# Last block's down-products ahead of the next group's loads, zeros written at once, and a new common order in a two-layer graph and expert kernel

## The edit

The late down-products and store of a group's last block are put into the list before the next group's first loads, where they stood behind the next block's first half. All three slot buffers are filled with zeros together, after the eighth expert weight; before, two were filled after the third and the last one behind the first group's scatters. The second group's preparation comes ahead of the LSTM weights in the main stream. In the first layer the second layernorm's scale is now part of the normalisation, so that one wide operation splits a chunk where four did; the logits are divided by that scale afterwards. `ORDER` is another string with the same streams.

```diff
-ORDER = ("............................z.....z....x..xx.xx.z.xzz.z.zxxxx......xx.xx.x.x.xxx..x..x..x.x...xx..x."
+ORDER = ("...................z........z...........xxx.x.xx.x....x...xx..xx.xxxx.xx..xxx..z..xxz...x.xxzzzxz..x"
...
-    steps = [("A",)] + prep(0) + [("W",)]
-    for i in range(1, NL0):
+    steps = [("A",)] + prep(0) + prep(1) + [("W",)]
+    for i in range(2, NL0):
         steps += prep(i)
...
             if half % 2 == 0:
+                if late is not None:
+                    plan.append(("D", late))
+                    late = None
                 if n in FIRST:
                     plan.append(("L", FIRST.index(n)))
                 plan.append(("Ua", n))
...
-        if late is not None and (half % 2 == 1 if mark == "x" else mark in "kvy"):
+        if late is not None and mark in "kvy":
             plan.append(("D", late))
             late = None
...
-            pool.wait_ge(weights_high, 3)
+            pool.wait_ge(weights_high, E)
...
-            fill_slots(0)
-            fill_slots(1)
+            for i in range(BUFFERS):
+                fill_slots(i)
...
-                if inst < BUFFERS - 2 and t0 + 4 == end:
-                    fill_slots(inst + 2)
...
-                        pe.wait_ge(slots_ready, 1)
+                        pe.wait_ge(slots_ready, 2)
...
-                act.activation(lxT[q % 2][:, 0:4 * P], bank(q % 2), ACT.Copy, scale=SC).then_inc(router_high, 1)
-                v, x4 = lnh[t0 // 4], lnx[:, q % 4 * 4:q % 4 * 4 + 4, :]
-                if l == 0:
-                    for t in range(4):
-                        z = t0 - first + t
-                        last = act.activation(v[:, t, 0:D], x4[:, t, :], ACT.Copy, scale=stat[:, 7, z:z + 1])
-                else:
-                    last = act.activation(v[:, :, 0:D], x4, ACT.Copy, scale=SC)
+                act.activation(lxT[q % 2][:, 0:4 * P], bank(q % 2), ACT.Copy).then_inc(router_high, 1)
+                last = act.activation(lnh[t0 // 4][:, :, 0:D], lnx[:, q % 4 * 4:q % 4 * 4 + 4, :], ACT.Copy)
                 last.then_inc(tokens_high, 1)
...
-                stt(z(1), z(0), -1.0, prstd[:, 0, 0:nt], ALU.mult, ALU.mult).then_inc(deviations_ready, 1)
                 if l == 0:
                     link(tt(z(7), root_in[:, 0, 0:nt], prstd[:, 0, 0:nt], ALU.mult))
-                    stt(z(7), z(7), SC, prstd[:, 1, 0:nt], ALU.mult, ALU.mult).then_inc(second_norm_ready, 1)
+                    link(stt(z(7), z(7), SC, prstd[:, 1, 0:nt], ALU.mult, ALU.mult))
+                    link(tt(z(5), z(7), prstd[:, 0, 0:nt], ALU.mult))
+                    mark(dve.reciprocal(z(6), z(7)))
+                else:
+                    mark(ts(z(5), prstd[:, 0, 0:nt], SC, None, ALU.mult))
+                    ch.wait()
+                stt(z(1), z(0), -1.0, z(5), ALU.mult, ALU.mult).then_inc(deviations_ready, 1)
...
-                v, x4 = lnh[t0 // 4], lnx[:, q % 4 * 4:q % 4 * 4 + 4, :]
-                if l == 0:
-                    if t0 == first:
-                        dve.wait_ge(second_norm_ready, inst + 1)
-                    for t in range(4):
-                        z = t0 - first + t
-                        last = stt(v[:, t, D:2 * D], x4[:, t, :], stat[:, 7, z:z + 1], v[:, t, 0:D],
-                                   ALU.mult, ALU.subtract)
-                else:
-                    last = stt(v[:, :, D:2 * D], x4, SC, v[:, :, 0:D], ALU.mult, ALU.subtract)
+                v = lnh[t0 // 4]
+                last = tt(v[:, :, D:2 * D], lnx[:, q % 4 * 4:q % 4 * 4 + 4, :], v[:, :, 0:D], ALU.subtract)
                 last.then_inc(tokens_low, 1)
...
-                link(stt(L, sm, UNSC, mid(brb[:, l, :], nt), ALU.mult, ALU.add))
+                if l == 0:
+                    link(tt(sm, sm, bc(stat[:, 6, 0:nt], E), ALU.mult))
+                link(stt(L, sm, 1.0 / SC if l == 0 else UNSC, mid(brb[:, l, :], nt), ALU.mult, ALU.add))
```

More of the change, by code:

```diff
@@ L97, in leave @@
         self.base, self.k, self.i = self.base + self.per * count, 0, None
-ORDER = ("............................z.....z....x..xx.xx.z.xzz.z.zxxxx......xx.xx.x.x.xxx..x..x..x.x...xx..x."
[L101 to L108, removed]
+ORDER = ("...................z........z...........xxx.x.xx.x....x...xx..xx.xxxx.xx..xxx..z..xxz...x.xxzzzxz..x"
+         ".xx.....y......xxyxxxxxxxxxkxxxxx.xxzxzxxxxxxxxxxxxxx.xxzkxxxxsxx.x..x.x.xxx..x.xxxxxxzzzzxxxxxzx.xx"
+         ".y..x.yxxx..xkx..xx..xxxyy..xkx.x.sxx.x.yx..xx.x..k..k.x..xx..xx..xs.x.xx..x..x..xx.y.x..x..xx..xx.x"
+         "....k.x..xx..xxx..k..xx....x..xxx..x..xx..xxsx.x.xx..xxx.....x......x.....x..x.x.xxzx......zx..xx.z."
+         "xzx....y.....vy.k....k.v.s..vv..vzzyvy...vvy.kxxx..x..xx..kx.x.xx..kx..x..xxx..x..x..xyyxs.x.xx.x..k"
+         "...xx..x..xx..k..xxx..ys.x.x..xx..x..x..x..xx..x..x...........x...x...xxx.zx.zxz.....xxk..x..xx..xzs"
+         ".x.xx..x..x.z.zxx..y....xxyx..xy.x....k.x..xx..xxkx...x.xxx..x..xx..xxx..x..x..xy..xxyyx.xx.x..x...x"
+         "....x.x..x.x.xxxxxxxxxxxxzzzxzxxxxxxxkxxxxxxxkxxkxxxyyyyyxxxxxxxxxxxxxxxxxkxxxxxxxxkxxkxxkxxxxxyxxxx"
+         "kxxky.ykkykykk")
 def main_steps():
@@ L384, in graph_moe_kernel @@
         deviations_ready = sem("deviations_ready")
-        second_norm_ready = sem("second_norm_ready")
         tokens_high = sem("tokens_high")
@@ L1114, in normalise_tokens @@
                     last = act.activation(lnx[:, q % 4 * 4 + t, :], xt[:, t0 + t, :], ACT.Identity,
-                                          bias=stat[:, 1, z:z + 1], scale=prstd[:, 0, z:z + 1])
+                                          bias=stat[:, 1, z:z + 1], scale=stat[:, 5, z:z + 1])
                 last.then_inc(tokens_normed_act, 1)
@@ L1120, in split_tokens @@
                 t0 = 4 * (q - l * NCH)
-                if t0 == first:
-                    if l == 0:
-                        act.wait_ge(second_norm_ready, inst + 1)
-                    else:
-                        for i, (_, a, b) in enumerate(GROUPS[0:NL0]):
-                            if a < end and b > first:
-                                act.wait_ge(scattered[i], 16 * (b - a) * TOP_K)
+                if t0 == first and l > 0:
+                    for i, (_, a, b) in enumerate(GROUPS[0:NL0]):
+                        if a < end and b > first:
+                            act.wait_ge(scattered[i], 16 * (b - a) * TOP_K)
                 act.wait_ge(tokens_turned, q + 1)
@@ L1494, in normalise_tokens @@
                     z = t0 - first + t
-                    last = ts(lnx[:, q % 4 * 4 + t, :], xt[:, t0 + t, :], stat[:, 0, z:z + 1], prstd[:, 0, z:z + 1],
+                    last = ts(lnx[:, q % 4 * 4 + t, :], xt[:, t0 + t, :], stat[:, 0, z:z + 1], stat[:, 5, z:z + 1],
                               ALU.subtract, ALU.mult)
@@ L1502, in split_tokens @@
                 dve.wait_ge(router_high, q + 1)
-                stt(lxT[q % 2][:, 4 * P:8 * P], bank(q % 2), SC, lxT[q % 2][:, 0:4 * P], ALU.mult, ALU.subtract)\
+                tt(lxT[q % 2][:, 4 * P:8 * P], bank(q % 2), lxT[q % 2][:, 0:4 * P], ALU.subtract)\
                     .then_inc(router_low, 1)
                 dve.wait_ge(tokens_high, q + 1)
-                v, x4 = lnh[t0 // 4], lnx[:, q % 4 * 4:q % 4 * 4 + 4, :]
-                if l == 0:
-                    if t0 == first:
-                        dve.wait_ge(second_norm_ready, inst + 1)
-                    for t in range(4):
-                        z = t0 - first + t
-                        last = stt(v[:, t, D:2 * D], x4[:, t, :], stat[:, 7, z:z + 1], v[:, t, 0:D],
-                                   ALU.mult, ALU.subtract)
-                else:
-                    last = stt(v[:, :, D:2 * D], x4, SC, v[:, :, 0:D], ALU.mult, ALU.subtract)
+                v = lnh[t0 // 4]
+                last = tt(v[:, :, D:2 * D], lnx[:, q % 4 * 4:q % 4 * 4 + 4, :], v[:, :, 0:D], ALU.subtract)
                 last.then_inc(tokens_low, 1)
```

## What the kernel has to compute

```python
x = x + _L0_gnn_ref(_layernorm(x), adj, ...)   # A_hat x, W1, batchnorm, relu, W2, batchnorm
x = x + _L0_ffn_ref(_layernorm(x), ...)        # router, softmax, top 2; layernorm again; W1, gelu, W2
x = x + _L1_gnn_ref(_layernorm(x), adj, ...)   # relu(adj (x Wg0)), relu(adj (h Wg1)), LSTMs for p = 1..4
x = x + _L1_ffn_ref(_layernorm(x), ...)        # top 2 of the logits, softmax; W1, gelu, W2
```

## The kernel as it stood

| what | value |
|---|---|
| time, median of 3 (lowest to highest) | 1289.23 us (1289.14 to 1291.54) |
| profiled execution, its own time | 1292.49 us |
| span of the profile | 1290.7 us |
| TensorE busy | 1053.7 us, 82% |
| VectorE busy | 747.2 us, 58% |
| ScalarE busy | 703.8 us, 55% |
| GpSimd busy | 534.6 us, 41% |

### One profiled run, no edit

One profiled execution on the slowest core, in us unless ns is written; L12 is line 12 of the kernel. 1 busy time (PEld: TensorE's weight loads), 2 busy tenths in 40 slices (PEclk: granted clock), 3 DMA queues, 4 the chain that ended last, 5 costly groups with the idle time before them and its releaser, 6 DMA issues. The chain is left out here.

```text
span 1290.7 us, 25066 instructions
## 1 busy us (share of the span) xinstructions
PE 1053.7 (82%) x7641; PEld 845.9 (66%) x7641; DVE 747.2 (58%) x2155; ACT 703.8 (55%) x1563; POOL 534.6 (41%) x592
## 2 busy tenths in 40 slices
PE   6889358978999799899897589898698899898940
PEld 4653346867988668678764457777566768797940
DVE  7857787645234656467846755676945467622232
ACT  3756464843566456566654456565556466544410
POOL 2400165767743730000077774000076662276555
PEclk9989558989999899999898898999799999998985
DMA  6640263343444321112225232111122234356632
GB/s 166 214 145 0 65 197 86 103 111 101 115 93 78 77 56 42 28 43 46 51 67 167 84 84 67 29 46 42 32 77 66 76 84 87 73 138 139 137 96 75
DMA packets 180120, 112.45 MB, mean 87 GB/s; under 512 B 105898, under 2 KB 162432, under 8 KB 180000
## 3 DMA queue, kind: packets, MB, share of 16 engines
q1 hardware_dynamic: 159488, 65.06, 20.5%
q0 software_dynamic: 20512, 45.84, 12.4%
HBM read 33.11 MB, written 55.44 MB: 69 GB/s over the span
## 5 line engine op out<-in xcount | busy, mean ns | idle before, releaser
L676 POOL DMA_INDIRECT arena<-slots_out,slot x256 | 248.6, 971 | 155.9 <-issue 97.8
L661 POOL DMA_INDIRECT slots_in<-hid,slot x208 | 204.4, 982 | 252.8 <-DVE slot L1582 189.3
L1206 ACT ACTIVATE hid<-ps,bsum 128x256 f32<-128x256 f32 (+2 forms) x312 | 155.8, 565 | 129.3 <-PE ps L946 88.2
L854 PE MATMUL ps<-hid,W1h 128*128 128x256 f16 x680 | 192.2, 283 | 16.2 <-DMA hid<-slots_in 15.2
L855 PE MATMUL ps<-hid,W1h 128*128 128x256 f16 x680 | 192.2, 283 | 0.0
L1159 ACT ACTIVATE arena<-ps,eb 128x256 f32<-128x256 f32 x340 | 136.8, 474 | 101.2 <-PE ps L856 97.5
L856 PE MATMUL ps<-hid,W1l 128*128 128x256 f16 x680 | 191.9, 282 | 0.0
L1159 ACT ACTIVATE hid<-ps,eb 128x256 f32<-128x256 f32 x340 | 136.5, 473 | 97.7 <-PE ps L856 93.6
L870 PE MATMUL ps<-W,arena 128*128 x1360 | 170.6, 280 | 9.6 <-DVE hid L1604 9.6
L1604 DVE TENSOR_TENSOR hid<-ps,eb 128x256 f32<-128x256 f32 x170 | 72.1, 424 | 182.1 <-PE ps L870 167.1
L661 POOL DMA_INDIRECT slots_in<-arena,slot x48 | 46.4, 966 | 304.6 <-DVE slot L1582 290.9
(11 more groups left out here) (251 smaller groups left out, 1863.1 us busy)
## 6 DMA issues: line engine op xcount, KB each, us to landing
slots_out<-hid SPq DMA_DIRECT2D x170, 128.0 KB
slots_in<-zero POOLq DMA_DIRECT2D x45, 256.0 KB, 6.1
arena<-in_L_ffn_W SPq DMA_DIRECT2D x16, 256.0 KB, 3.1
arena<-slots_out,slot POOLq DMA_INDIRECT x256
out<-x_tok SPq DMA_DIRECT2D x16, 256.0 KB
slots_in<-hid,slot POOLq DMA_INDIRECT x208, 2.3
hid<-slots_in SPq DMA_TRANSPOSE x170
eb<-in_L_ffn_b SPq DMA_DIRECT2D x2, 512.0 KB, 11.8
```

Source lines behind the costliest of these rows:

```text
L661: pool.indirect_dma_start(slots_in[b], bass.IndirectOffsetOnAxis(ap=slot[:, l, k, t:t + 1], axis=0), lnh[t // 4][:, t % 4, :], None).then_ ...
L676: pool.indirect_dma_start(ygat[:, t % (4 * RINGC), k, :], None, slots_out[inst], bass.IndirectOffsetOnAxis(ap=slot[:, l, k, t:t + 1], axis ...
L854: mm(o, wh, b[:, 0:BLK], start=True, stop=False)
L1206: act.activation(gate[:, gt, 0:w], ps[:, gt, 0:w], ACT.Tanh, scale=(1.0 if gt == 2 else 0.5) / (SC * HSC), bias=bsum[:, (p - 1) * 4 + gt:( ...
```

## On the chip

The edit saved 0.89% of the run time.

The changed kernel takes 1281.56 us (median of 7, 1278.5 to 1284.19) against 1291.54 us for the kernel before (median of 7); the ratio is 0.9911, with a 95% interval from 0.989 to 0.9932. That is 11.5 us less (0.0089 x 1291.54), between 8.8 and 14.2 us; the two medians lie 10.0 us apart. The profiled execution took 1279.73 us, its span is 1278.0 us.

A forecast was written before the change was run, and what follows sets the result against it. The prediction took VectorE's chain from the first group's slots to the second's as the path, not TensorE. Its terms, -6.5 - 2 + 2 - 2, gave some 9 us gained: 1280 us, range 1270 to 1290 us.

The forecast's parts named there:

- the zeros: Early zeros now follow the last expert weight and no longer share queues with the weight loads: an estimated 2 us gained.
- the path to the second group's slots: VectorE's chain from the first group's slots to the second's: scatters should start about 6.5 us earlier.
- given back: LSTM turns on TensorE move into the first group's blocks and take back about 2 us of the gain.
- the boundaries: Six group boundaries: late down-products (1.8 us) fill waits, some loads stand behind a store; 2 us gained over all.
- The wide split: First layer: one 512-wide operation replaces four splits of 1.14 us, priced at its neighbour's 0.69 us; 2.7 us over six chunks.
- The moved LSTM weights: Seven low halves of the LSTM weights leave VectorE's chain between the two groups' slots: 4.3 us less.
- TensorE's wait of 7.4 us at the second group's first load: Start of the second group, load behind its 48 scatters: most of the 7.4 us was to go.
- The chain that the forecast read near 1162 us: Boundary where scatters are long done: loads now stand behind a store, with 2.44 us of load behind it.
- The adverse case, loads behind the late store: Loads behind the store cost 3 us at each of four boundaries, LSTM units another 3; about 1295 us; slower 0.13.

## Looking back

### Why the prediction was nearly right in the time and off in the parts

The forecast was 1280 us with 9 us gained; the kernel took 1281.56 us, 11.5 us less by the ratio of 0.9911 (0.989 to 0.9932), 10.0 us by the medians. The main cause is one that the forecast had at a third of its size: the zeros no longer go out beside the expert weight loads. With that edit alone the kernel took 0.9941 of the time before (1285.97 us), and with it undone in the changed kernel the ratio was 0.9955 (1290.0 us) instead of 0.9911.

That the total came out so near is in part luck. The zeros gave 4.3 us more than forecast and the path to the second group's slots 1.5 us more; against that, 1 to 3 us more were given back than forecast (an estimate, below), and the 2 us for the boundaries do not show. The forecast was also counted from 1289.23 us, and the kernel before took 1291.54 us in the runs beside the changed one.

- **Zeros, forecast 2 us, measured 6.3 us: this is the step that failed.** The forecast took the early zeros to cost what the sharing of queues with the weight loads costs, and no row stood behind its 2 us. What the trace shows is a stall with a tail: one weight load landed only after 8.2 us, where the median without the zeros is 2.6 us, TensorE waited 3.62 us for it, its granted clock in the 6 us around the wait was 0.63, and two steps behind the wait took twice their time (1.84 for 0.95 us, 3.76 for 1.98 us). The end of the first graph layer moved from 130.0 to 123.7 us, to 124.1 us with the zeros alone, and back to 130.1 us with them put back in the changed kernel, where the last buffer's zeros cost another 2.8 us beside the first group's block loads (42.6 instead of 39.8 us between the two groups' slots). The long stop between two stretches at full clock was there to be seen in the kernel before, in the waits of the graph layer ("PE ps L791 <- DMA arena<-in_L_ffn_W: 3.6, 1, 3.6").
- **The zeros stay out of the way later.** The forecast feared nothing there, and rightly: the fill of all three buffers started at 82.9 us, its last issue was at 108.0 us, and the first scatters came only after the slots at 146.93 us.
- **The path to the second group's slots, forecast 6.5 us, measured 8.0 us** (47.8 us from the first group's slots with the zeros alone, 39.8 us in the changed kernel). The wide split took 0.68 us, as forecast from its neighbour. The moved LSTM weights and the new string are the larger part: with both put back together, 5.6 of the 8.0 us were lost; what either does alone was not tried.
- **TensorE's wait of 7.4 us at the second group's first load, forecast to go for the most part, fell to 4.4 us.** The load was there 16.3 us earlier, but the zeros and the shorter path brought TensorE there 13.2 us earlier as well.
- **What is given back, forecast 2 us, more by the landmarks.** The second group's slots are 9.0 us earlier than with the zeros alone, the second graph unit 3.1 us and the last block 4.6 us. TensorE's turns of the LSTM weights went from idle time before the first group's blocks into the stretch of those blocks: there, from 185.33 to 192.28 us, they take 3.9 us of work and 3.0 us of waits. That would cover the 5.9 us between 9.0 and 3.1 us, but the new string moves other steps there too, and the two were not tried apart. By these landmarks some 3 to 5 of the 8.0 us reach the end (an estimate: the first LSTM weight load, ahead of which the kernels with the zeros moved have the same steps, lies anywhere from 123.2 to 125.8 us in their profiles); by the timed runs, all that is not zeros is worth 5.8 us, for with only the zeros put back the changed kernel took 0.9955 of the time before.
- **Boundaries, forecast 2 us gained.** A group's late down-products and store now stand ahead of the next group's first loads. They do fill a wait: with them alone put back, TensorE waited 8.11 instead of 5.28 us for the sixth group's first load. But this rule changes the list at that boundary alone, of five between the six groups, and the time without it, 0.9902 (0.987 to 0.9935), does not resolve it. The chain that the forecast read near 1162 us in the kernel before was no sign of the new rule: a gather ahead of that load had already pulled the last store in front of it there.
- **The adverse case, loads behind the late store, is real but not with this string.** With the old string and the late products ahead of the loads, the fifth group's first load left at 998.62 us, behind an LSTM step and a store, though the last scatter had started at 988.95 us. The new string puts that store well ahead of the load. What every single part of the new string is worth was not tried.

GpSimd's zeros filled the DMA engines (share 1.01 to 1.03) while one of the sync engine's weight loads landed only after 8.2 us, against 3.5 us at most in the changed kernel. The Trainium skill's page "DMA: Bandwidth & Descriptors", section "Issuing engines are not separate DMA queues", says that transfers started by different engines run on the same 16 DMA engines and interleave. The trace agrees.

After the 3.62 us without work the same eight matmuls took 3.76 instead of 1.98 us, and the granted clock was 1.00 again from 72 us on. The Trainium skill's page "TensorE: Matmul & The Clock Gate", section "What's actually happening", has two levels of the clock, 1.2 and 2.4 GHz. The trace agrees: the slow step took 1.9 times as long, so it ran at the lower level for nearly all of its time.

### What to carry to other kernels

A bulk transfer that nobody waits for yet still costs time if a small load on the path runs beside it: here 6.3 us beside the expert weights, and in the changed kernel another 2.8 us beside the first group's block loads. Place it where no engine waits for memory, here the 40 us before the first LSTM weight load (in the kernel before, the DMA share from 96 to 114 us was 0.00). Price a stall of TensorE with its tail, the slower steps behind it, and not by the wait alone. When work is moved off a path into a stretch where TensorE is busy, subtract it there; and putting a store ahead of a load on one queue helps only where the result is ready before the load could leave: with the old string the load waited behind such a store until 998.62 us, though the last scatter before it had started at 988.95 us.

### What the runs showed that was not expected

The price of one late load was 1.7 times its wait: 3.62 us without work cost 6.3 us, as two steps ran at half speed behind it. The zeros wrote 12.2 MB (93 blocks of 128 KB) from 82.9 us on, with up to 416 GB/s moved in a 6 us window, and did not lengthen the graph layer there. From the same point of TensorE's work in that layer (62.13 us in the changed kernel, 68.33 us in the kernel before) to the first LSTM weight load it took 61.6 us with them and 61.7 us without.

```profile
90.00:96.00 6.00, 6.00 (x12) 2.41 (x11) 2.94 (x5) 3.10 (x5) 6.00 (x12) 0.77 1.03 416
96.00:102.00 6.00, 6.00 (x14) 2.26 (x14) 4.66 (x7) 4.86 (x7) 6.00 (x12) 1.00 1.03 402
```

These two windows of the changed kernel have TensorE busy throughout (6.00 of 6 us), with the DMA engines as full (1.03) as in the stretch where the kernel before stood still.
